# Attention with relative position bias on one core: score tiles of a step laid over two quads, bias groups spread out, half of the stored band read earlier, batches written out

## What was changed

Over a step, one score tile is made in each unit: units 0 to 7 make tiles 8 to 15 of quad G + 1, units 8 to 15 make tiles 0 to 7 of quad G + 2. The maxima are finished in unit 8 and turned in unit 10, and the seven bias groups lie in units 8, 9 and 11 to 15, one in each. Projections of queries and keys move from units 6 and 8 to units 3 and 5, with their evacuations and splits. The first half of the band of quad G + 3 is read back as soon as it is stored, within the same step; the second half is read at the start of the next step, as before. GpSimd stores the maxima after all three low parts, and not between the second and the third. The loop over the middle batches is written out.

```diff
-        def spread(counts, first):
-
-            ends = np.cumsum(counts)
-            return {first + i: list(range(int(e - n), int(e))) for i, (n, e) in enumerate(zip(counts, ends))}
-
-        S_AT = spread([2, 1, 2, 1, 2, 1, 2, 1, 2, 1, 1], 0)
-        MAX_AT, TURN_MAX_AT = 10, 11
-        E_AT = spread([1, 1, 2, 2, 1], 11)
+
+
+        HALF = HI // 2
+        FILL_AT = {un: [("S", HALF + un)] for un in range(2 * HALF)}
+        for un, kind, g, first in ((8, "E", 0, 0), (9, "E", 1, 0), (10, "M", 0, 1), (11, "E", 2, 1), (12, "E", 3, 0),
+                                   (13, "E", 4, 1), (14, "E", 5, 0), (15, "E", 6, 0)):
+            FILL_AT[un].insert(0 if first else 1, (kind, g))
+        FILL_ORDER = [fill for un in range(2 * HALF) for fill in FILL_AT[un]]
+        MAX_AT, TURN_MAX_AT = 8, 10
         E_SIZES = [3, 3, 2, 2, 2, 2, 2]
         E_ENDS = [int(n) for n in np.cumsum(E_SIZES)]
-
-        FILL_MAX, FILL_E = HI, HI + 1
-        FILLS = FILL_E + len(E_SIZES)
-        assert FILLS % 3 == 0 and E_ENDS[-1] == HI and max(E_SIZES) * NREL <= 512
+        assert len(FILL_ORDER) % 3 == 0 and E_ENDS[-1] == HI and max(E_SIZES) * NREL <= 512
+
+        def bank_of(fill):
+            return FB[FILL_ORDER.index(fill) % 3]
+
         PV_LAST_AT, OT_AT, TURN_AT, NORM_AT = 1, 2, 4, 5
         PV_AT = {7: 0, 10: 1, 13: 2}
 
         ITEM_X = [0, 1, 2]
-        QK_AT = {6: 0, 8: 1}
-        ITEM_AT = {7: [0], 9: [1], 11: [2]}
-        SPLIT_AT = {8: [0], 10: [1], 12: [2]}
+        QK_AT = {3: 0, 5: 1}
+        ITEM_AT = {4: [0], 6: [1], 8: [2]}
+        SPLIT_AT = {5: [0], 7: [1], 9: [2]}
...
+        def scored(s, k):
+
+            if k < HI:
+                return (s.G + 1, s.p1q, s.p1b, k) if s.p1 else None
+            return (s.G + 2, s.next_q, s.next_b, k - HI) if s.p1_next else None
+
+        def step_before(s):
+            if not isinstance(s.b, int):
+                return None
+            b, qd = (s.b, s.qd - 1) if s.qd else (s.b - 1, NQ - 1)
+            return Step(b, qd, first=b < 0, last=b == NB - 1)
+
+        def in_step(s, fill):
+            kind, k = fill
+            return {"S": lambda: scored(s, k) is not None, "E": lambda: s.p0, "M": lambda: s.p1}[kind]()
+
...
-            for qd in range(NQ):
-                emit(Step(0, qd))
-            if NB > 2:
-                with eng.Fori(1, NB - 1) as b:
-                    for qd in range(NQ):
-                        emit(Step(b, qd))
+            for b in range(NB - 1):
+                for qd in range(NQ):
+                    emit(Step(b, qd))
             for qd in range(NQ):
                 emit(Step(NB - 1, qd, last=True))
...
+            def read_rows(s, half, quad):
+
+                q = (s.qd + quad) % NQ
+                sp.wait_ge(S(f"bias_out{half}"), 16 * (s.G + quad + 1))
+                n0, whole = half * HALF, HALF - 2
+                src = bass.AP(bias_d.tensor, bias_d[q % 2, n0, 0, 0:1].offset,
+                              [[EPITCH - 1, P], [P * EPITCH, whole], [1, EPITCH]])
+                sp.dma_start(win[:, q, half * whole:(half + 1) * whole], src).then_inc(S(f"win{q}_{half}"), 16)
+                w0 = 2 * whole + 2 * half
+                for lower in range(2):
+                    p0 = lower * CLIP
+                    src = bass.AP(bias_d.tensor, bias_d[q % 2, n0 + whole, 0, 0:1].offset + p0 * (EPITCH - 1) + lower * P,
+                                  [[EPITCH - 1, CLIP], [P * EPITCH, 2], [1, P]])
+                    sp.dma_start(win[p0:p0 + CLIP, q, w0:w0 + 2, lower * P:(lower + 1) * P], src).then_inc(S(f"win{q}_{half}"), 16)
+
             def emit(s):
                 if s.p0:
 
@@ -431,20 +461,7 @@
                     for k in range(2):
                         sp.dma_start(opsk[0:KROWS, s.p0q, k], parts_d[s.p0b, 1 + k, mt, :, h0:h0 + QH]).then_inc(S(f"ops{s.p0q}"), 16)
                 if s.rb:
-
-                    q = (s.qd + 2) % NQ
-                    for half in range(2):
-                        sp.wait_ge(S(f"bias_out{half}"), 16 * (s.G + 3))
-                        n0, whole = half * HALF, HALF - 2
-                        src = bass.AP(bias_d.tensor, bias_d[q % 2, n0, 0, 0:1].offset,
-                                      [[EPITCH - 1, P], [P * EPITCH, whole], [1, EPITCH]])
-                        sp.dma_start(win[:, q, half * whole:(half + 1) * whole], src).then_inc(S(f"win{q}_{half}"), 16)
-                        w0 = 2 * whole + 2 * half
-                        for lower in range(2):
-                            p0 = lower * CLIP
-                            src = bass.AP(bias_d.tensor, bias_d[q % 2, n0 + whole, 0, 0:1].offset + p0 * (EPITCH - 1) + lower * P,
-                                          [[EPITCH - 1, CLIP], [P * EPITCH, 2], [1, P]])
-                            sp.dma_start(win[p0:p0 + CLIP, q, w0:w0 + 2, lower * P:(lower + 1) * P], src).then_inc(S(f"win{q}_{half}"), 16)
+                    read_rows(s, 1, 2)
                 if s.proj:
                     n = s.b + 1
                     for c in range(3):
@@ -466,6 +483,8 @@
                         wait(sp, S(f"win{s.p1q}_{half}"), 48 * (s.p1b + 1) if s.p1 else 0)
                         sp.dma_start(bias_d[s.p0q % 2, hs].rearrange("h p c -> p h c")[:, :, 0:NREL],
                                      bias_sb[:, half]).then_inc(S(f"bias_out{half}"), 16)
+                        if half == 0:
+                            read_rows(s, 0, 3)
...
                 if s.proj:
                     for c in range(3):
-                        if c == 2 and s.p1:
-                            store_maxima(s)
                         split_low(s, c)
+                    if s.p1:
+                        store_maxima(s)
                 spread_rows(s)
...
+            def scores(s, k):
+                quad = scored(s, k)
+                if quad is None:
+                    return
+                fill_read(s, ("S", k))
+                G, slot, b, un = quad
+                q, keys, bank = opsq[0:KROWS, slot], opsk[0:KROWS, slot], bank_of(("S", k))
                 for (to, h, rows), pieces in zip(rows_in(un), score_plan(un)):
                     for c0, X, j0, m in pieces:
-                        mm = pe.matmul(bank[to, c0:c0 + m], q[:, h, rows], k[:, X, h, j0:j0 + m], start=True, stop=True)
+                        mm = pe.matmul(bank[to, c0:c0 + m], q[:, h, rows], keys[:, X, h, j0:j0 + m], start=True, stop=True)
                 mm.then_inc(S("s_done"), 1)
+
+            def turn_maxima(s):
+                pe.wait_ge(S("mparts_done"), s.G + 2)
+                fill_read(s, ("M", 0))
+                pe.transpose(bank_of(("M", 0))[0:2 * HI, 0:P], mparts[:], ident[:]).then_inc(S("max_turned"), 1)
 
             def bias(s, g):
 
                 if g == 0:
                     pe.wait_ge(S(f"ops{s.p0q}"), 48 * (s.p0b + 1))
-                    if not s.p1:
-                        wait(pe, S("e_done"), HI * (s.G + 3))
-                fill_read(s, FILL_E + g)
+                fill_read(s, ("E", g))
...
+                    for kind, k in FILL_AT[un]:
+                        if kind == "S":
+                            scores(s, k)
+                        elif kind == "M" and s.p1:
+                            turn_maxima(s)
+                        elif kind == "E" and s.p0:
+                            bias(s, k)
                     if s.proj and un in QK_AT:
                         project_qk(s, QK_AT[un])
...
+            def maximum(s, k):
+                quad = scored(s, k)
+                if quad is None:
+                    return
+                G, slot, b, un = quad
+                bank = bank_of(("S", k))
                 if un % HALF == 0:
-                    dve.wait_ge(S(f"win{s.p1q}_{un // HALF}"), 48 * (s.p1b + 1))
-                dve.wait_ge(S("s_done"), HI * (s.G + 1) + un + 1)
-                wait(dve, S("max_done"), HI * (s.G + 1) + un - 1)
-                v.tensor_reduce(mrest[:, un:un + 1], FB[un % 3][:, EPITCH:L], AX.X, ALU.max)
-                v.tensor_tensor_reduce(dump[:, un % 2, 0:EPITCH], FB[un % 3][:, 0:EPITCH], win[:, s.p1q, window_at(un), 0:EPITCH],
+                    dve.wait_ge(S(f"win{slot}_{un // HALF}"), 48 * (b + 1))
+                dve.wait_ge(S("s_done"), HI * G + un + 1)
+                wait(dve, S("max_done"), HI * G + un - 1)
+                v.tensor_reduce(mrest[:, un:un + 1], bank[:, EPITCH:L], AX.X, ALU.max)
+                v.tensor_tensor_reduce(dump[:, un % 2, 0:EPITCH], bank[:, 0:EPITCH], win[:, slot, window_at(un), 0:EPITCH],
                                        1.0, -3.4028234663852886e38, ALU.add, ALU.max, mwin[:, un:un + 1]).then_inc(S("max_done"), 1)
...
-                    if s.p1:
-                        for f in S_AT.get(un, []):
-                            maximum(s, f)
                     if un == MAX_AT and s.p1:
 
                         dve.wait_ge(S("max_done"), HI * (s.G + 2))
@@ -1339,9 +1374,12 @@
```

(71 more changed lines are left out.)

## The program it belongs to

```python
xn = _layernorm(x)
qh, kh, vh = heads of (xn @ in_proj_weight.T + in_proj_bias)   # (b, h, l, d), d = 16; qh / sqrt(d)
scores = jnp.einsum('bhid,bhjd->bhij', qh, kh)
rel = jnp.clip(pos[None, :] - pos[:, None], -64, 64) + 64
bias_r = jnp.einsum('bhid,rd->bhir', qh, rel_pe)               # 129 values for each row
bias = take_along_axis(bias_r, rel, axis=-1)
attn = softmax(scores + bias, axis=-1)
s = einsum('bhij,bhjd->bhid', attn, vh) ... @ out_w.T + out_b
x + s * silu(x_mlp)                                            # x_mlp: the routed MLP of xn
```

## Baseline

| | |
|---|---|
| time, median of three | 2283.22 us |
| profiled execution, own time | 2288.54 us |
| its span | 2286.9 us |
| TensorE (PE) busy | 1913.8 us, 84% |
| weight loads (PEld) busy | 1230.5 us, 54% |
| VectorE (DVE) busy | 1611.6 us, 70% |
| ScalarE (ACT) busy | 894.2 us, 39% |
| GpSimd (POOL) busy | 732.0 us, 32% |
| DMA, mean | 210 GB/s; 480.47 MB moved |
| copy of the weighted values (`oT`), once per step, x64 | first at 267.9 us, last at 1756.2 us |
| VectorE, mean of each of the instructions of one score tile | 421 ns, 415 ns, 83 ns |

### Its profile

How to read it: one execution, slowest core, us unless ns; L and a number is a source line. 1 busy time by engine, 2 the same in 40 slices (tenths; PEclk the granted TensorE clock), 3 DMA queues, 4 the chain that set the end, 5 groups by cost and what they waited for, 6 DMA issues and landing times.

```text
span 2286.9 us, 52472 instructions
## 1 busy us (share of the span) xinstructions
PE 1913.8 (84%) x13779; PEld 1230.5 (54%) x13781; DVE 1611.6 (70%) x5834; ACT 894.2 (39%) x1939; POOL 732.0 (32%) x1044
## 2 busy tenths in 40 slices
PE   5823899999999999998999899999997688887665
PEld 5711555555555555555555555555554566665443
DVE  4569888887888878887888888788873233334566
ACT  1100344444444444444444444444444333332222
POOL 2310122322223222232222332222322444445565
PEclk9985899999999999999999999999999899999899
DMA  7645988888888878888888889788872544446787
GB/s 238 208 165 138 256 217 242 239 238 218 234 234 239 238 218 237 227 239 219 226 226 237 231 229 239 205 233 237 230 186 88 170 128 130 127 132 182 235 254 235
DMA packets 504897, 480.47 MB, mean 210 GB/s; under 512 B 42912, under 2 KB 474288, under 8 KB 504768
## 3 DMA queue, kind: packets, MB, share of 16 engines
q1 hardware_dynamic: 448640, 407.95, 63.9%
q0 software_dynamic: 28448, 44.76, 7.1%
q10 hardware_dynamic: 27680, 26.52, 3.8%
HBM read 278.64 MB, written 199.89 MB: 209 GB/s over the span
## 4 chain that ended last, share of the span: by engine, by line
PE 43%; issue 28%; DVE 13%; DMA 8%; POOL 3%; SPq 2%; ACT 1%; DVEq 1%; ACTq 0%; POOLq 0%
PE bank L784 6%; PE bank L891 6%; PE bank L758 5%; PE bank L730 5%; DMA xT<-xn_cols 4%; DVE dump L1285 4%; PE bank L902 3%; DMA opsq<-mrow 3%; PE bank L842 2%; PE bank L683 2%; PE bank L883 2%; PE bank L734 2%; PE bank L733 2%; PE bank L816 2%; DVE mrest L1284 2%
## 5 line engine op out<-in xcount | busy, mean ns | idle before, releaser
L1032 ACT ACTIVATE probs<-bank 128x512 f32<-128x512 f32 x1024 | 607.2, 597 | 815.4 <-PE bank L734 801.5
L1284 DVE TENSOR_REDUCE mrest<-bank 128x1 f32<-128x256 f32 x1024 | 431.1, 421 | 195.1 <-PE bank L758 163.9
L1285 DVE CUSTOM_DVE_ANT_0 dump<-bank,arena 128x256 bf16<-128x256 f32 x1024 | 424.8, 415 | 0.0
L758 PE MATMUL bank<-opsk,opsq 96*128 96x128 bf16 (+4 forms) x3072 | 374.7, 263 | 25.2 <-DVE mwin L1285 22.4
L730 PE MATMUL bank<-ident,arena 128*128 128x128 f32 x1536 | 353.0, 284 | 0.9 <-ACT probs L1032 0.9
L1297 DVE SCALAR_TENSOR_TENSOR bias_sb<-tri,bank 128x129 f32<-128x129 f32 x1024 | 286.5, 348 | 60.9 <-PE bank L773 60.8
L567 POOL TENSOR_TENSOR parts<-x,parts 128x512 bf16<-128x512 f32 x96 | 111.4, 1160 | 671.0 <-DVE parts L1308 670.7
L730 PEld LDWEIGHTS bank<-ident,arena 128*128 128x128 f32 x1536 | 193.0, 142 | 206.3 <-issue 110.5
L758 PEld LDWEIGHTS bank<-opsk,opsq 96*128 96x128 bf16 (+1 forms) x3072 | 195.2, 102 | 194.9 <-issue 106.5
L733 PE MATMUL bank<-opsq,opsk 98*128 98x64 bf16 (+3 forms) x1024 | 281.7, 275 | 0.0
L734 PE MATMUL bank<-opsq,opsk 98*128 98x448 bf16 (+3 forms) x1024 | 280.4, 274 | 0.0
(11 more groups left out here) (145 smaller groups left out, 2789.9 us busy)
## 6 DMA issues: line engine op xcount, KB each, us to landing
arena<-bias_rows SPq DMA_DIRECT2D x128, 768.0 KB, 9.1
bias_rows<-bias_sb SPq DMA_DIRECT2D x128, 516.0 KB, 5.7
opsk<-qk_parts SPq DMA_DIRECT2D x128, 384.0 KB, 7.9
qk_parts<-parts SPq DMA_DIRECT2D x96, 384.0 KB
qk_parts<-parts SPq DMA_DIRECT2D x96, 256.0 KB
opsq<-qk_parts SPq DMA_DIRECT2D x64, 384.0 KB, 6.9
expert_out<-arena SPq DMA_DIRECT2D x144, 128.0 KB
arena<-bias_rows SPq DMA_DIRECT2D x256, 64.0 KB, 8.9
```

What stands on the lines that cost most here:

```text
L758: mm = pe.matmul(bank[to, c0:c0 + m], q[:, h, rows], k[:, X, h, j0:j0 + m], start=True, stop=True)
L1032: a.activation(probs[:, J % 2, h], ST[un % 2][:, :], ACT.Exp).then_inc(S("exp_done"), 1)
L1284: v.tensor_reduce(mrest[:, un:un + 1], FB[un % 3][:, EPITCH:L], AX.X, ALU.max)
L1285: v.tensor_tensor_reduce(dump[:, un % 2, 0:EPITCH], FB[un % 3][:, 0:EPITCH], win[:, s.p1q, window_at(un), 0:EPITCH], 1.0, -3.4028234663852 ...
```

## On the chip

The kernel now needs 10.0% more time.

The changed kernel takes 2522.78 us (median of four runs, 2514.63 to 2530.58) against 2284.18 us: a ratio of 1.0999, with a 95% interval of 1.092 to 1.1079. The forecast was 2230 us.

What follows compares the result with a forecast made beforehand. It took TensorE to set the pace in the attention, with only its idle time and waits to win: 2283 - 70 (waits) + 22 (projection deadlines) - 5 (loop written out), about 2230 us, range 2165 to 2290 us.

Steps and rivals of the forecast that it cites:

- the price of the new deadlines: Attention steps: projection of a new batch moves to unit 3, about 1.5 us in each of 15 batches, 22 us back.
- the forecast's sum: Whole kernel: 2283 - 70 + 22 - 5, about 2230 us.
- The strongest way to be wrong that the forecast named: DMA queue, 0.85 busy, delivers operands and early half band late: 2 us in 62 steps, 124 us, about 2354 us; slower: 0.10.
- whether the band itself would come in time: Half band written (5.4 us), then read (9.1 us), within about 20 us of an attention step; that should just hold.
- The step from unit 6 to unit 3: New batch's projection comes some 5 us after issue of the xT load, which takes 6.4 us: 22 us over 15 batches.
- two thirds of 1.7 us per step: Attention: part of TensorE's waits on bias groups, maxima and score tiles won back, over 62 steps about 70 us less.
- The wait for the stored maxima: TensorE's 9.9 us wait in 800 to 1200 us; turning the maxima one unit earlier hides most of it.
- Forecast at 5 us: Middle batches: writing them out should save little, perhaps 5 us.

## Looking back

### Why the prediction was wrong

The forecast was 2230 us, faster; the change made the kernel 10% slower, 2522.8 against 2284.2 us. The main cause: the change asks for several things earlier in a step than they are ready, TensorE stalls for them, and behind the longer stalls it runs at 1.2 GHz instead of 2.4. Over the attention it idled 105 us more (224 against 118), and the same matmuls took 110 us longer (1479.5 against 1369.6 us busy) at a granted clock of 0.92 against 0.99. The step that failed is the price of the new deadlines: the forecast's sum had 22 us for them, all for the projections' input, nothing for operands, for VectorE or for the clock.

The ratios below are each taken to the kernel before in the same set of runs; it took 2284.2 to 2309.2 us in them. The shares hold for one order: first the wait for operands is taken out, then the earlier projections. In the other order they come out otherwise, as said below.

**Operands (5.9 of the 10 points, taken out first).** The strongest way to be wrong that the forecast named was this one: the operands of a quad, wanted for its bias values at unit 8 and no longer at unit 11, come late. It was priced at 124 us, left out of the sum, and slower by over 2% was given a chance of 0.10. With bias matmuls that read another quad's operands, which were already there (so the bias is not the right one, but the work is the same), the kernel took 2395.1 us, 128 us less: 1.0405 of the kernel before in place of 1.0999. That the price came near was luck: in place of 2 us in each of 62 steps the trace names 87 us, in 31 waits of 2.8 us on average, and the clock behind them costs the rest. Without these waits TensorE's idle time over the attention fell by 75 us and its busy time, at a better clock (0.94), by 38 us. The reason that the forecast gave was not the one: it had the operands late because the DMA is busy. The DMA's busy share fell from 0.82 to 0.71, and the operands took 8.0 us to land against 7.9. They are issued at the start of a step at the earliest, and unit 8 comes about 10 us in; in one step, begun at 840.6 us, they were issued from 842.5 to 844.7 us, TensorE wanted them at 850.8 and waited 1.4 us.

**The half band's early read.** The forecast asked whether the band itself would come in time, and that held: no wait for it is seen. What it left out is that the queue which issues it must wait for the store to land before it can issue anything else (107 us of such waits from 800 to 1200 us, over both halves, against 10.9 before), and the operands of the next step stand behind the first half's. With the read moved to the next step, and nothing waiting for that band, the kernel took 2470.2 us (1.0686) and the wait for operands fell from 87 to 39 us. With the bias groups moved back to units 11 to 15 instead, it fell to 6 us (2449.4 us, 1.061). So the earlier deadline is what turns the late issue into a stall, and the early read makes the issue later; the two are not separable into shares.

**Projections (3.9 points, taken out second).** The step from unit 6 to unit 3 was forecast at 22 us, 15 times 1.5, for the input not yet loaded. That wait measured 31 us, 14 times 2.2: in the projection at 815 us the input was issued 3.8 us before it was wanted, and not 5. The larger part was not in the sum: VectorE. Two splits, about 1.5 us each, now stand ahead of the maxima of unit 8, and a bias group three places behind waits in the same bank for the maximum of a tile: 69 us of waits, 29 times, about 2.4 us each and long enough for the clock to fall. Once operands were out of the way, putting the projections back, and the store of the maxima with them, took the kernel from 2395.1 to 2303.3 us. Put back alone they made it slower, 2564.4 us (1.1131): the wait for operands grew from 87 to 245 us. The trace shows the parts stored later by the queue that issues the operands; that this is the reason was not tried by a run of its own. The two causes, the deadline of the operands and the earlier projections, hide each other: either one removed alone leaves the kernel 4% or more slower than before, both removed leave it at 1.002 (0.9983 to 1.0057).

**The gain.** The forecast took two thirds of 1.7 us per step for an even load of VectorE, some 70 us. It did not come even without the new stalls. The kernel with both causes removed and the loop written out is at 1.002; the kernel before with only its loop written out is at 0.9803, 45 us less. So what is left of the change costs about 2 points. In the traces of these two kernels 27 us of it lie between the first copy of the weighted values and the last, and 11 us ahead of the first, while the pipeline fills. The wait for the stored maxima did shrink as forecast (34.8 to 7.1 us, these two kernels, 300 to 1740 us), but TensorE's waits for VectorE grew, from 11.4 + 45.4 = 57 us to 40.2 + 30.2 + 19.6 = 90 us. One tile per unit is even only over the tiles: units 8 to 15 also hold all bias groups. That those units are the reason was read from the plan and not tried by a run of its own.

**The loop.** Forecast at 5 us; written out alone it gave 2258.2 us, a ratio of 0.9803 (0.9744 to 0.9862). The sign was right, the size was not: the trace of the kernel before has nine pauses of VectorE of 2.5 to 3.1 us between 300 and 1740 us, 23.6 us in all, that wait for nothing else in the profile; most lie the length of a turn of the loop apart, about 95 us, or a multiple of it. From the first copy of the weighted values to the last, the written-out kernel took 24 us less.

**The clock** had no term in the sum at all, and is half of what the attention lost, 110 of 215 us.

### What to carry to other kernels

When work is moved to an earlier unit of a software pipeline, list for each moved piece what it reads and when that lands, and compare it with the unit's time at once: here 8.0 us of transfer, started at best with the step, against 10 us until the unit that reads it was no slack once anything else stood in the queue. Don't let a queue that issues urgent loads wait for a store to land in order to read it back; without that the wait for the urgent load was 39 us and not 87. Here most stalls of TensorE of some 2 us or more cost more than themselves, since the matmuls behind them ran at half clock: of 215 us lost in the attention, 110 were that. And when one undo makes things worse, try it together with the other before dropping it.

### What the runs showed of the hardware

Behind stalls of 1.90 and 2.40 us the granted clock stood at its lower level, behind one of 1.39 us it did not. Over the whole attention of the changed kernel, the clock granted in the 4 us behind a stall was below 0.9 on average for 64 of the 69 stalls of 1.75 us or more, and for none of the 7 between 1.0 and 1.75 us. As the sum, 105 us more idle time came with 110 us more busy time.

A tiny VectorE instruction was held up by GpSimd. The cast of 128x16 maxima takes 174 ns at the median of the kernel before, and never more than 176. In the changed kernel, where the split's subtraction on GpSimd falls on the same moment, it took up to 1147 ns, over 900 ns in 30 of its 64 times. With the projections, and so the splits, back in their old units, none of the 64 took over 176 ns. Timeline of the changed kernel:

```profile
826.77 1.15 POOL L586 TENSOR_TENSOR parts<-x,parts 128x512 bf16<-128x512 f32 x1 [1.71 <-DVE parts L1346]
826.80 1.14 DVE L1373 CAST mhigh<-mwin 128x16 bf16<-128x16 f32 x1
827.98 0.17 DVE L1375 CAST mparts<-mhigh 128x16 f32<-128x16 bf16 x1
```

The cast starts 0.03 us behind the subtraction and ends with it. The Trainium skill, "SBUF — State Buffer", section "Who interferes with whom", says that a cast which runs in a two-port mode and a GpSimd instruction take turns at one pair of ports, the later one blocked for the whole instruction; the trace agrees on the blocking, with 1.14 us against 0.17; in which mode this cast runs, no run shows. By the timeline it adds about a microsecond to the very chain that TensorE waits for in the steps with a projection; no run took it out alone.

Branching back cost more than the forecast had: written out, the same instructions took 24 us less over the attention (1464.1 against 1488.3 us from the first to the last copy of the weighted values), of which TensorE's idle time is 15 us.
